# Two convolutions on one chip: another order of the half blocks, DOWN as the first product, sooner loads, and matmuls on ones in two gaps

### What does this kernel compute?

```python
# _gn: group normalisation with 4 groups of 2 channels
x = x + conv13x13_depthwise(_gn(x), L0_conv_w, reflect padding)
x = x + conv3x3_full(_gn(x), binarize(L1_conv_weight), edge padding) + L1_conv_bias
```

### Which lines change?

In the first tile DOWN comes before MID and UP; `nth` and `place` translate between a product's number and its place. Its full blocks are issued as each operand is ready. From then on UP runs its full blocks first and its half blocks last, and they are followed by the half blocks of the next tile's MID and DOWN, then the full blocks of MID and of DOWN. In the tile in which the next group's statistics are averaged, DOWN's half blocks stand after MID's full blocks. TensorE multiplies a tile of ones into a free bank, 10 and 12 times at the start, 8 and 10 times between the stages. The last pieces of the third channel, the second band of weights and the second edge are loaded after earlier side copies than before.

```diff
+FIRST_PRODUCTS = (DOWN, MID, UP)
...
+        def nth(m):
+            return FIRST_PRODUCTS[m] if m < PARTS else m
+        def place(m):
+            return FIRST_PRODUCTS.index(m) + 1 if m < PARTS else m + 1
...
-                sp.wait_ge(lo_ready, m + 1)
+                sp.wait_ge(lo_ready, place(m))
...
-                    stack_side(m + LEAD)
-                    if 0 <= m < LEAD:
-                        load_piece(2, PIECES - LEAD + m)
+                    stack_side(nth(m + LEAD))
+                    if m == 0:
+                        load_piece(2, PIECES - LEAD)
+                        load_band(1)
+                        load_edge(1)
+                    if m == 1:
+                        load_piece(2, PIECES - LEAD + 1)
+                        load_piece(2, PIECES - LEAD + 2)
+                    if m == 2:
+                        load_piece(2, PIECES - 1)
...
-                    if m == UP:
-                        load_band(1)
-                        load_edge(1)
...
+            nc.gpsimd.memset(sign[:], 1.0).then_inc(filler_ready, 1)
...
+            def first_full_blocks():
+                m = FIRST_PRODUCTS[0]
+                w0 = m * BLK_W
+                for wt, src, ready in ((whi, hi, whi_ready), (whi, lo, lo_ready), (wlo, hi, wlo_ready)):
+                    pe.wait_ge(ready, 1)
+                    for j in range(2):
+                        for a in (0, 4):
+                            nc.tensor.matmul(sums(0, m)[:, a:a + 4, :], wt[0][:, w0 + j * P:w0 + (j + 1) * P],
+                                             part_rows(src[m])[:, a:a + 4, j:j + J_OUT],
+                                             start=ready is whi_ready and j == 0, stop=False)
+            def keep_busy(count):
+                for _ in range(count):
+                    nc.tensor.matmul(acc[:, 0, 0:NB1], sign[:, 0:P], sign[:], start=True, stop=True)
...
             pe.wait_ge(average_ready, 1)
+            pe.wait_ge(filler_ready, 1)
+            pe.wait_ge(*piece_of(1, PIECES - 2))
+            keep_busy(10)
             average_means(0)
             average_vars(0)
...
+            keep_busy(12)
+            for n in range(CHUNKS):
+                k = n // TILES
                 g, tile = divmod(n, GROUP_CHUNKS)
+                mid, down, up = [PARTS * n + part for part in (MID, DOWN, UP)]
+                averages = g + 1 < NG and tile == GROUP_CHUNKS - 2
+                if n == 0:
+                    first_full_blocks()
+                    half_blocks(down, False, True).then_inc(part_done, 1)
+                if n >= 2:
+                    pe.wait_ge(*up_rows(n - 2))
+                pe.wait_ge(weights_ready, k + 1)
+                pe.wait_ge(lo_ready, place(mid))
+                half_blocks(mid, True, False)
+                if averages:
+                    average_vars(g + 1)
+                if n > 0 and not averages:
+                    after(pe, down_rows_ready, n - 1)
+                    pe.wait_ge(lo_ready, place(down))
+                    half_blocks(down, True, False)
+                full_blocks(mid, False, True).then_inc(part_done, 1)
+                if averages:
...
+                    half_blocks(down, True, False)
+                if n > 0:
+                    full_blocks(down, False, True).then_inc(part_done, 1)
...
+                pe.wait_ge(half_ready, n + 1)
+                pe.wait_ge(lo_ready, place(up))
+                if n + 1 < CHUNKS:
+                    full_blocks(up, False, False)
+                    half_blocks(up, False, True).then_inc(part_done, 1)
...
             pe.wait_ge(signs_ready, 1)
+            pe.wait_ge(*up_rows(CHUNKS - 2))
+            keep_busy(8)
...
             nc.tensor.matmul(mean_sums, average[:], part_sums[:], start=True, stop=True).then_inc(sums_done, 1)
+            keep_busy(10)
...
-            high_part(0)
+            high_part(FIRST_PRODUCTS[0])
             high_weights(0)
...
-            low_half(0)
+            low_half(FIRST_PRODUCTS[0])
             low_weights(0)
+            low_half(FIRST_PRODUCTS[1])
             mix_weights(0)
-            for m in range(1, LEAD):
+            for m in map(nth, range(2, LEAD)):
```

More of the change, by code:

```diff
@@ L184, in build @@
         average_ready, act_gate_ready = sem("average_ready"), sem("act_gate_ready")
+        filler_ready = sem("filler_ready")
         channel_read = sem("channel_read")
@@ L461, in mix @@
                         pool.wait_ge(*piece_of(k, i))
-                    after(pool, lo_ready, PARTS * (n - 2) + DOWN + 1)
+                    if n >= 2:
+                        pool.wait_ge(lo_ready, place(PARTS * (n - 2) + DOWN))
                 else:
@@ L528, in _ @@
             pe.wait_ge(average_ready, 1)
+            pe.wait_ge(filler_ready, 1)
+            pe.wait_ge(*piece_of(1, PIECES - 2))
+            keep_busy(10)
             average_means(0)
             average_vars(0)
-            for m in range(PARTS * CHUNKS):
-                n, part = divmod(m, PARTS)
-                k, r = n // TILES, m % RING
+            keep_busy(12)
+            for n in range(CHUNKS):
+                k = n // TILES
                 g, tile = divmod(n, GROUP_CHUNKS)
-                if g + 1 < NG and (tile, part) == (GROUP_CHUNKS - 3, UP):
+                mid, down, up = [PARTS * n + part for part in (MID, DOWN, UP)]
[3 more added lines that the diff above has]
+                    half_blocks(down, False, True).then_inc(part_done, 1)
+                if n >= 2:
+                    pe.wait_ge(*up_rows(n - 2))
[10 more added lines that the diff above has]
+                if averages:
+                    pe.wait_ge(down_rows_ready, n - 1)
+                    pe.wait_ge(mean_ready, g + 2)
+                    pe.wait_ge(var_ready, g + 2)
+                    pe.wait_ge(lo_ready, place(down))
+                    half_blocks(down, True, False)
+                if n > 0:
+                    full_blocks(down, False, True).then_inc(part_done, 1)
+                if g + 1 < NG and tile == GROUP_CHUNKS - 3:
@@ L537, in _ @@
                     pe.wait_ge(down_rows_ready, n)
                     average_means(g + 1)
[L539 to L550, removed]
-                else:
-                    pe.wait_ge(half_ready, n + 1)
@@ L553, in _ @@
[L553 to L564, removed]
@@ L565, in _ @@
-                mm.then_inc(part_done, 1)
+                pe.wait_ge(half_ready, n + 1)
[3 more added lines that the diff above has]
+                    half_blocks(up, False, True).then_inc(part_done, 1)
+                else:
+                    half_blocks(up, False, False)
+                    full_blocks(up, False, True, (0,)).then_inc(part_done, 1)
+                    full_blocks(up, False, True, (4,)).then_inc(part_done, 1)
@@ L644, in high_part @@
                 act.wait_ge(gain_ready, g + 1)
-                after(act, part_done, m - RING + 1)
+                if m >= RING:
+                    act.wait_ge(part_done, place(m - RING))
                 nc.scalar.activation(part_rows(hi[m % RING]), part_source(n, part), ACT.Identity,
@@ L652, in copy_half @@
                 k = n // TILES
-                act.wait_ge(part_done, PARTS * n + MID + 1)
+                act.wait_ge(part_done, place(PARTS * n + MID))
                 after(act, down_rows_ready, n - 1)
@@ L716, in _ @@
             centre(0)
-            high_part(0)
+            high_part(FIRST_PRODUCTS[0])
             high_weights(0)
-            for m in range(1, LEAD):
-                if m % PARTS == MID:
+            for m in map(nth, range(1, LEAD)):
+                if m >= PARTS and m % PARTS == MID:
                     centre(m // PARTS)
@@ L928, in low_half @@
                 g = n // GROUP_CHUNKS
-                dve.wait_ge(hi_ready, m + 1)
+                dve.wait_ge(hi_ready, place(m))
                 nc.vector.scalar_tensor_tensor(out=part_rows(lo[m % RING]), in0=part_source(n, part),
@@ L937, in finish_down @@
                 dve.wait_ge(half_ready, n + 1)
-                dve.wait_ge(part_done, PARTS * n + DOWN + 1)
+                dve.wait_ge(part_done, place(PARTS * n + DOWN))
                 if n >= Y_TILES:
```

### What did one profiled run look like?

How to read it: one execution, slowest core, us unless ns; L and a number is a source line. 1 busy time by engine, 2 the same in 40 slices (tenths; PEclk the granted TensorE clock), 3 DMA queues, 4 the chain that set the end, 5 groups by cost and what they waited for, 6 DMA issues and landing times.

```text
span 588.9 us, 8011 instructions; the slowest of 8 cores (580.2 to 588.9 us)
## 1 busy us (share of the span) xinstructions
PE 529.1 (90%) x2914; PEld 238.4 (40%) x2914; DVE 481.8 (82%) x552; ACT 425.0 (72%) x429; POOL 130.9 (22%) x69
## 2 busy tenths in 40 slices
PE   0009799999999999999999999979999999999997
PEld 0003234443444434444334444335555555555553
DVE  3779879779998688998679995489988888887894
ACT  1036859778898868988787877489888876767770
POOL 1406324343443424444343340000000000000000
PEclk9999979999999999999999999979999999999999
DMA  8985899989989999978879999997999999999867
GB/s 232 316 268 149 260 301 263 264 235 265 268 230 281 262 246 252 267 216 220 201 178 270 232 247 246 255 277 211 328 348 338 342 334 341 331 336 356 320 223 245
DMA packets 112445, 158.31 MB, mean 269 GB/s; under 512 B 6687, under 2 KB 85407, under 8 KB 112407
## 3 DMA queue, kind: packets, MB, share of 16 engines
q1 hardware_dynamic: 39474, 91.75, 54.7%
q10 hardware_dynamic: 72933, 66.06, 36.3%
HBM read 74.82 MB, written 67.11 MB: 241 GB/s over the span
## 4 chain that ended last, share of the span: by engine, by line
PE 58%; DMA 26%; DVE 6%; SPq 5%; ACT 2%; issue 2%; ACTq 0%; DVEq 0%
PE acc L505 41%; DMA x<-y 16%; PE acc L522 11%; PE acc L600 4%; DMA x<-in_xb 3%; DMA halves<-y 3%; SPq L321 2%; DMA x<-x 2%; DVE halves L930 2%; DMA sides<-halves 2%; SPq L377 2%; SPq L363 1%; DVE xbn L848 1%; DVE x L1013 1%; PE acc L595 1%
## 5 line engine op out<-in xcount | busy, mean ns | idle before, releaser
L505 PE MATMUL acc<-halves,both_weights 128*128 128x512 f16 x1152 | 264.5, 386 | 7.3 <-DVE both_weights L923 5.6
L600 PE MATMUL acc<-x,sign 128*128 128x512 f16 x584 | 177.4, 386 | 3.6 <-ACT x L768 3.0
L505 PEld LDWEIGHTS acc<-halves,both_weights 128*128 128x128 f16 x1152 | 109.6, 99 | 157.4 <-issue 29.6
L930 DVE SCALAR_TENSOR_TENSOR halves<-x,gain,halves 128x1040 f16<-128x1040 f32 x64 | 93.0, 1454 | 18.0 <-ACT halves L647 17.9
L467 POOL TENSOR_TENSOR mixed<-x 128x1040 f32<-128x1040 f32 x32 | 64.6, 2018 | 152.6 <-DVE halves L930 143.0
L848 DVE BATCH_NORM_STATS2 xbn<-x 128x6 f32<-128x508 f32 (+1 forms) x128 | 79.2, 669 | 17.2 <-DMA x<-in_xb 17.1
L1013 DVE TENSOR_TENSOR x<-halves,x 128x2048 f16<-128x2048 f32 (+2 forms) x39 | 83.8, 2151 | 10.1 <-ACT x L761 9.9
L467 POOL TENSOR_TENSOR x<-x 128x1040 f32<-128x1040 f32 x32 | 66.0, 2062 | 67.2 <-DVE halves L930 59.0
L655 ACT ACTIVATE halves_y<-acc,level,unscale 128x1024 f32<-128x1024 f32 x32 | 38.5, 1205 | 57.4 <-PE acc L505 30.2
L522 PE MATMUL acc<-halves,both_weights 64*128 64x512 f16 x288 | 72.1, 380 | 5.2 <-DMA sides<-halves 3.7
L600 PEld LDWEIGHTS acc<-x,sign 128*128 128x128 f16 x584 | 53.8, 98 | 51.9 <-ACT x L768 3.7
(11 more groups left out here) (107 smaller groups left out, 447.1 us busy)
## 6 DMA issues: line engine op xcount, KB each, us to landing
y<-yst ACTq DMA_DIRECT2D x31, 1024.0 KB, 6.8
x<-in_xb SPq DMA_DIRECT2D x56, 520.0 KB, 6.1
y<-yst ACTq DMA_DIRECT2D x21, 896.0 KB, 10.5
x<-y SPq DMA_DIRECT2D x31, 448.0 KB
sides<-halves SPq DMA_DIRECT2D x96, 130.0 KB, 4.6
y<-spare_out ACTq DMA_DIRECT2D x7, 896.0 KB, 10.5
x<-y SPq DMA_DIRECT2D x22, 256.0 KB, 5.2
y<-both_weights ACTq DMA_DIRECT2D x6, 896.0 KB, 10.2
```

The source lines that it names most:

```text
L505: mm = nc.tensor.matmul(sums(n, part)[:, a:a + 4, :], wt[k % 2][:, w:w + P], part_rows(src[r])[:, a:a + 4, j:j + J_OUT], start=starts and ...
L600: mm = nc.tensor.matmul(out, wt, src[:, c0 + tap - 1:c1 + tap - 1, 1:1 + J_OUT], start=first, stop=last)
L930: nc.vector.scalar_tensor_tensor(out=part_rows(lo[m % RING]), in0=part_source(n, part), scalar=gain[g % 2][:], in1=part_rows(hi[m % RING]) ...
```

### What were the times without the change?

| What | Value |
|---|---|
| Time, median of 3 runs | 592.93 us (589.52 to 679.65) |
| Profiled execution, time | 590.82 us |
| Profiled execution, span of the slowest core | 588.9 us (cores 580.2 to 588.9) |
| PE busy | 529.1 us (90%) |
| VectorE (DVE) busy | 481.8 us (82%) |
| ScalarE (ACT) busy | 425.0 us (72%) |
| TensorE's longest waits | 36.5 us (first statistics), 5.6 us (weights), 3.7 us (a side copy), 3.0 us and 2.1 us (between the stages) |
| Granted TensorE clock, mean of a core | 0.988 to 0.997 |

### Did it help?

Slower: a run takes 0.98% more time than it did.

The changed kernel takes 597.08 us (median of 13 runs; lowest 595.05) where the kernel before takes 591.99 us (13 runs; lowest 588.35). The ratio is 1.0098, with a 95% interval of 1.008 to 1.0116: it is slower by about 1%. Some executions of both kernels run with one die at a lower clock (up to 680 us); they are left out of every ratio here. In the profiled execution the cores take 589.0 to 593.1 us, against 580.2 to 588.9 before, on average 591.0 against 585.0.

The account below looks back on a forecast made before the run. The prediction took TensorE to bound the kernel in the middle of the first stage. Gains of 4 + 2 + 3 + 1.5, about 10.5 us, which transfers might partly take back, led to 582.5 us, range 574 to 591.

Parts of the forecast that it names:

- the sum of four gains: Whole kernel: 4 us from fewer half-block groups, 2 at the start, 3 near 70 us, 1.5 between the stages.
- the strongest way to end slower: Several tiles: copies needed one product sooner make TensorE wait, clock falling; about 606 us; slower by over 2% given 0.03.
- Fewer changes between full and half blocks save 4 us: First stage: 48 half-block groups become about 35, each saving about 0.32 us, some 4 us in all.
- the 0.32 taken from the period of two products: Mid first stage: two products recur after 6.72 us, thirty slots need 6.40; entering and leaving half blocks costs about 0.32.
- the 13 groups that the prediction counted: First stage: half-block groups saved when three products' half blocks stand together, about 35 instead of 48.
- DOWN first and matmuls on ones give 2 us at the start: First product: matmuls on ones return up to 2.6 us, DOWN first shortens the 5.59 us wait; counted as 2 us.
- DOWN first drops the centring from the wait: Before the first product: DOWN first takes the centring and the weight sum out of the 5.59 us wait.
- Sooner loads give 3 us back near 70 us: Near 70 us: fewer transfers ahead of side copies return 3 of 7.2 us lost to a wait and half speed.
- The fillers give 1.5 us between the stages: Between the stages: clock of 0.93 over 50 us costs 3.5 us; matmuls on ones return about 1.5.

### Why was the prediction wrong?

The prediction was 582.5 us, faster by about 10 us, as the sum of four gains. The kernel became slower, with a ratio of 1.0098 (1.008 to 1.0116).

**The main cause.** The step that failed is a wait that the sum leaves out. In the new order the half blocks of a tile's DOWN stand ahead of the full blocks of its MID, so the side copy that they read is needed one product sooner. The prediction named this as the strongest way to end slower, but put it at nothing in its 582.5 us. In the third tile that copy lands late, 70.2 to 74.6 us into the span on the eight cores, behind loads of later channels. TensorE stood still while 12 full matmuls whose operands were there waited behind the half blocks, and then did them partly at half speed. (The Trainium skill, "TensorE: Matmul & The Clock Gate", section "Step-by-step: what each phase is for", says that matmuls stay in program order; the trace agrees: on core 5 of the changed kernel TensorE waits 3.40 us for the copy with the full blocks behind it.) In the second and third tile TensorE waited 4.1 us on average over the cores instead of 2.0, and full matmuls ran at half speed behind the wait on all eight cores instead of three; the two tiles took 26.46 us instead of 23.07. With the old order put back in the third tile and nothing else, they took 22.30 us, and the ratio fell from 1.0098 to 1.0051 (1.0024 to 1.0078): that tile's order makes about half of the loss. With the sooner loads and the first tile as before, but the regrouping kept, the kernel still had a ratio of 1.0072 (1.0047 to 1.0097); with the first four tiles wholly in the old order as well, 1.002 (0.9996 to 1.0044). The rest of the loss is 1.5 us in the first tile and 1.5 us in the tiles behind the fifth, each told below.

**"Fewer changes between full and half blocks save 4 us": the mechanism was right, the size too large, and the gain did not last.** An undisturbed pair of tiles takes 19.97 us instead of 20.18: the one group of half blocks that it saves is worth 0.21 us, not the 0.32 taken from the period of two products. (That sum took 6.40 us for 30 matmuls; at the measured 2.61 us for 12 they take 6.53, which leaves 0.2 of the 6.72.) With the 13 groups that the prediction counted that is 2.7 us. It was more than given back. At the first tile of each new channel pair TensorE now waits 1.3 us, while VectorE still makes the weights, instead of 0.6, and the two tiles around each of these three places take 21.49 us instead of 20.92. Near 320 us every core waits 0.6 to 1.9 us, nearly always for side copies that had been in time before, and the two tiles there take 21.48 us instead of 20.18. From the end of the fifth tile to the end of the 31st the changed kernel needs 269.76 us, the old one 268.27.

**"DOWN first and matmuls on ones give 2 us at the start": this was wrong; 1.5 us were lost.** The first matmul of the first product did come sooner, 5.35 us after the first matmul of the inputs' statistics instead of 7.30, and the first 12 took 3.4 us instead of 4.9 (means over the cores). But the half blocks behind them need the first side copy, and that did not come sooner: counted from the same matmul it landed after 11.1 us, before after 10.4. When the half blocks of two products were done, 0.3 us of the gain were left (13.3 us instead of 13.6). The prediction said that DOWN first drops the centring from the wait; it does not. The diff changes which high part is made first and leaves the centring ahead of it, as the trace of the changed kernel shows on ScalarE, core 5: centring (L680), then the high part (L694).

```profile
39.31 1.15 ACT L680 ACTIVATE x<-x,unmean 128x1040 f32<-128x1040 f32 x1
40.45 1.16 ACT L694 ACTIVATE halves<-mixed,gain 128x1040 f16<-128x1040 f32 x1
```

And with DOWN done first, nothing stands between MID and UP of that tile while ScalarE copies MID's sums out, so UP waits another 1.30 us on every core; that is most of the loss here, and half speed behind the wait for the copy, on three cores, is the rest. With the old first tile the changed kernel needs 19.00 us to its end instead of 21.22, the kernel before 19.68. The 0.7 us between 19.00 and 19.68 are what the matmuls on ones bring here, as the order and the operands of that tile are then those of before.

**"Sooner loads give 3 us back near 70 us": missed.** Alone in the kernel before they gave a ratio of 0.9971 (0.9947 to 0.9994), some 1.7 us. There they delayed the side copies of the sixth and seventh product by 3.0 and 4.6 us, and brought the ninth's 1.5 us sooner (means over the cores, counted from the first matmul of the statistics). In the old order full blocks cover the delay: the second and third tile took 23.14 us with these loads and 23.07 without. In the new order they do not.

**"The fillers give 1.5 us between the stages": missed.** The clock did stay higher there, 0.97 instead of 0.93 over 50 us on the slowest core, and on four of the eight cores the second stage now starts without half speed. The 16th matmul of that stage ends 4.8 us after the start of its first instead of 5.3 (means over the cores), but the 64th ends after 13.8 to 13.9 us on every core of both kernels. On the four cores without half speed TensorE waits 1.3 us ahead of the 33rd matmul for ScalarE, which finishes the next unit of its input (L829), as on core 1 of the changed kernel:

```profile
399.29 1.93 PE L646 MATMUL acc<-x,sign 128*128 128x512 f16 x8 [1.32 <-ACT x L829]
```

The prediction did name the case that happened, copies needed one product sooner, TensorE waiting and the clock falling, but for several tiles and 606 us. The late copies cost most in one tile, and that was enough, as the other gains were small or absorbed.

### What carries over to other kernels?

Before moving an instruction forward in an engine that works in order, ask what stands behind it and when its operand lands in the worst place, not in the middle of the kernel: here the regrouping won 0.2 us in each undisturbed pair of tiles and cost 3 to 4 us in the one tile where transfers were backed up. Put the work whose operands are there ahead of the work that waits for a transfer, where transfers are late. Doing so in the first four tiles only brought this kernel back to about the time of before (ratio 1.002), not ahead of it. A gain ahead of a wait is worth little until the wait goes: taking 2.2 us out of the first tile made the two tiles behind it 1.7 us longer.

### What did the runs show of the hardware that was not expected?

Two tiles with two groups of concurrent half-array matmuls (18 in each) take 0.21 us less than with three groups of 12, though the matmuls are the same; entering and leaving such a group costs about that much. The rows at full speed say the same: 12 more full matmuls take 2.61 us (36 in 8.00, 24 in 5.39), so 30 of them would take 6.53, and a pair of products before, 24 full matmuls and six concurrent pairs, took 6.72.

A wait can cost more than its length: with the sooner loads and the first tile put back, after a wait of 6.83 us on core 1, the granted clock was half for a while, and 36 full matmuls took 9.08 us instead of 8.00. In the kernel before five of the eight cores came through the tiles behind the first without such a stretch, in the changed kernel none did. The matmuls on ones let the first 12 full matmuls run at 2.78 us on core 5, where they took 5.20 on the slowest core before, but the clock could fall in the wait right behind them: the next 12 took 3.71 us on core 5.

Matmuls on ones that keep the clock up did not shorten a stretch that ScalarE paces: here, between the stages, they brought 0.5 us by the 16th matmul of the second stage and nothing by the 64th.
